# ScalarE instead of VectorE makes the normalised rows of the first FFN

### Which function is being tuned?

```python
def _layernorm(x, axis=-1, eps=1e-05):
    m = jnp.mean(x, axis=axis, keepdims=True)
    v = jnp.var(x, axis=axis, keepdims=True)
    return (x - m) / jnp.sqrt(v + eps)
...
        scores = jax.nn.softmax(xf @ gate_w.T, axis=-1)
        biased = scores + gate_b
        _, idx = lax.top_k(biased, K)
        w = jnp.take_along_axis(scores, idx, axis=-1) * ROUTER_SCALE
...
    x = x + 0.5 * _L0_ffn_ref(_layernorm(x), ...)
    x = x + _L0_attn_ref(_layernorm(x), ...)
    x = x + 0.5 * _L0_ffn_ref(_layernorm(x), ...)
```

### What does the change do?

For the first FFN, VectorE only turns the mean into minus the mean times the inverse root, in place. ScalarE then makes each row tile as scale times x plus bias, in the same slots, after its own wait for the buffer. The second FFN and attention keep VectorE for this.

```diff
--- before.py
+++ after.py
@@ -411,6 +411,7 @@
         init_done, cast_done, moved, w_hi = sem("init_done"), sem("cast_done"), sem("moved"), sem("w_hi")
         wa_ready, we_ready, w2_ready, ws_ready, lnf_done = (
             sem(k) for k in ("wa_ready", "we_ready", "w2_ready", "ws_ready", "lnf_done"))
+        scale_done = sem("scale_done")
         norm, route, xsum, tabs = Tick(sem("norm")), Tick(sem("route")), Tick(sem("xsum")), Tick(sem("tabs"))
         xn_done, xna_done, xh_done, lg_done, sl_done = (sem(k) for k in ("xn_done", "xna_done", "xh_done", "lg_done", "sl_done"))
         upto_done = sem("upto_done")
@@ -755,6 +756,20 @@
                     act_fn(ws_h[:], wsf[:, 0:O_OUT], ACT.Copy).then_inc(w_hi, 1)
 
             def prep(i, name):
+                if name in ("norm0", "norm1") and i < B:
+                    h, k = int(name[-1]), xn_no(i)
+                    m, r = mv[i % 4], ri[i % 4]
+                    if h == 0:
+                        act.wait_ge(scale_done, i + 1)
+                        if scattered_by(i, k):
+                            act.wait_ge(scattered[k], scattered_by(i, k))
+                        else:
+                            act.wait_ge(init_done, 2)
+                    for t in range(4 * h, 4 * h + 4):
+                        last = act_fn(xn[k][:, t * XW:t * XW + D - 1], xtile(i, t)[:, 0:D - 1], ACT.Identity,
+                                      scale=r[:, t:t + 1].bitcast(F32), bias=m[:, t, 0:1])
+                    last.then_inc(xn_done, 1)
+                    return
                 if name in ("split0", "split1"):
                     h = int(name[-1])
                     u = use["xt", i, h]
@@ -1022,6 +1037,14 @@
                 elif name in ("norm0", "norm1"):
                     h = int(name[-1])
                     k = xn_no(i)
+                    if i < B:
+
+                        if h == 0:
+                            m, r = mv[mv_of["prep", i] % 4], ri[mv_of["prep", i] % 4]
+                            dve.wait_ge(norm.sem, norm_at["prep", i])
+                            v.scalar_tensor_tensor(m[:, :, 0], m[:, :, 0], -1.0, r[:].bitcast(F32), ALU.mult, ALU.mult)\
+                                .then_inc(scale_done, 1)
+                        return
                     if h == 0:
                         if scattered_by(i, k):
                             dve.wait_ge(scattered[k], scattered_by(i, k))
```

### Where does the old version spend its time?

One profiled execution on the slowest core, in us unless ns is written; L12 is line 12 of the kernel. 1 busy time (PEld: TensorE's weight loads), 2 busy tenths in 40 slices (PEclk: granted clock), 3 DMA queues, 4 the chain that ended last, 5 costly groups with the idle time before them and its releaser, 6 DMA issues.

```text
span 1121.7 us, 20999 instructions
## 1 busy us (share of the span) xinstructions
PE 959.5 (86%) x6008; PEld 856.3 (76%) x6008; DVE 799.8 (71%) x2461; ACT 643.4 (57%) x1219; POOL 545.2 (49%) x552
## 2 busy tenths in 40 slices
PE   2756579989999899999999999999998988799940
PEld 1546468989998777877878787878878888799940
DVE  5887888665578677798887878786667765455853
ACT  4222146546776678576767676867455555477720
POOL 1177655540277437760505050505052677777772
PEclk9877799999999999999999999999899999899985
DMA  9311233234455211110101010101212333433765
GB/s 373 123 47 53 88 89 105 93 118 135 125 166 147 74 43 45 50 38 3 38 3 37 1 39 1 39 1 39 58 44 58 84 92 87 126 111 109 235 200 188
DMA packets 65150, 98.24 MB, mean 88 GB/s; under 512 B 14000, under 2 KB 48432, under 8 KB 64368
## 3 DMA queue, kind: packets, MB, share of 16 engines
q1 hardware_dynamic: 47760, 61.34, 17.7%
q0 software_dynamic: 17280, 35.56, 10.1%
HBM read 51.36 MB, written 49.48 MB: 90 GB/s over the span
## 4 chain that ended last, share of the span: by engine, by line
PE 64%; DVE 17%; issue 7%; ACT 5%; POOL 3%; DMA 2%; SPq 2%; POOLq 0%; DVEq 0%; ACTq 0%
PE accs L509 4%; PE rp L509 4%; PE rp L623 4%; PE accs L511 4%; PE accs L510 4%; PE rp L510 4%; PE rp L511 4%; PE rp L625 4%; PE rp L624 4%; PE m L515 3%; PE rp L567 3%; PE rp L568 3%; PE rp L613 3%; POOL ys L1388 3%; PE accs L641 3%
## 5 line engine op out<-in xcount | busy, mean ns | idle before, releaser
L1364 POOL DMA_INDIRECT xs<-xn,idx x256 | 259.2, 1013 | 378.8 <-DVE idx L1111 278.0
L1409 POOL DMA_INDIRECT yg<-ys,row x128 | 131.7, 1029 | 113.2 <-DMA ys<-yo 66.9
L1388 POOL DMA_INDIRECT ys<-v_lf,ids x156 | 150.9, 967 | 65.1 <-issue 43.6
L1215 DVE TENSOR_TENSOR es_l<-rp,es_h 128x256 fp32r<-128x256 f32 x156 | 65.9, 422 | 119.3 <-ACT u L817 118.9
L898 ACT ACTIVATE ua<-rp 128x1024 f32<-128x1024 f32 x64 | 65.5, 1024 | 119.6 <-PE rp L511 118.6
L623 PE MATMUL rp<-wb,es_h 128*128 x312 | 115.3, 369 | 9.4 <-issue 7.7
L808 ACT ACTIVATE es_h<-rp 128x256 fp32r<-128x256 f32 x156 | 59.6, 383 | 107.5 <-PE rp L625 101.8
L509 PE MATMUL accs<-a_h,v_h 128*128 128x512 f32 x256 | 105.6, 413 | 6.4 <-DVE gate L1324 4.5
L511 PE MATMUL accs<-a_l,v_h 128*128 128x512 f32 x256 | 102.7, 401 | 0.0
L510 PE MATMUL accs<-a_h,v_l 128*128 128x512 f32 x256 | 102.4, 400 | 0.0
L625 PE MATMUL rp<-wb,es_h 128*128 x312 | 101.9, 327 | 0.0
(11 more groups left out here) (211 smaller groups left out, 2848.5 us busy)
## 6 DMA issues: line engine op xcount, KB each, us to landing
xld<-xs SPq DMA_DIRECT2D x78, 130.0 KB
xld<-xs SPq DMA_DIRECT2D x78, 128.0 KB
ys<-yo SPq DMA_DIRECT2D x78, 128.0 KB, 2.1
yz<-ys SPq DMA_DIRECT2D x32, 256.0 KB, 4.3
X<-x SPq DMA_DIRECT2D x8, 512.0 KB, 16.6
xs<-xn,idx POOLq DMA_INDIRECT x256
out<-X SPq DMA_DIRECT2D x16, 256.0 KB, 3.1
ys<-v_lf,ids POOLq DMA_INDIRECT x156, 2.5
```

The costliest lines, as they stand in the source:

```text
L1364: gp.indirect_dma_start(out=xs[g.k], out_offset=at, in_=xn_tile(i, t, g.width), in_offset=None)\
L1388: gp.indirect_dma_start(out=ys[TILES[f][m][0].k], out_offset=at, in_=tile(leaving(m), k), in_offset=None)\
L1409: gp.indirect_dma_start(out=yg[:, at % 4, q, j, :], out_offset=None, in_=ys[g.k], in_offset=place)\
```

### How long did it take before?

| what | value |
|---|---|
| median of 3 runs | 1121.58 us (1121.55 to 1123.42) |
| the profiled execution | 1123.53 us, span in the profile 1121.7 us |
| PE busy | 959.5 us (86%) |
| DVE busy | 799.8 us (71%) |
| ACT busy | 643.4 us (57%) |
| POOL busy | 545.2 us (49%) |

### Faster or slower?

Run time went up by 0.71%.

The kernel with the change took 1129.77 us (median of 5 runs, 1129.21 to 1132.56), against 1121.55 us of the kernel before in the same comparison: a ratio of 1.0071, 95% interval 1.0054 to 1.0087. It became slower by about 8 us. The profiled execution took 1129.21 us, its span 1127.4 us.

The account below looks back on a forecast made before the run. The routing loop, about 21 us a batch, was taken as limited by GpSimd's 20.2 us of scatters. Three 0.5 us gains offset the first batch's 1.5 us; 1 us net beside experts gave 1120.5 us, range 1116.5 to 1124.0.

Parts of the forecast that it names:

- the price of a tile: First FFN's normalised rows: one row tile on ScalarE takes 0.30 to 0.32 us, so eight take some 2.4 us.
- Batch 0: First batch: ScalarE makes its eight tiles before the 2.55 us cast of expert weights, so the splits come about 1.5 us later.
- The loop of a batch: Routing ahead of the experts, about 21 us a batch: up to 0.8 us off, counted as about 0.5.
- The bound of GpSimd's scatters: Sixteen scatters take 20.2 us a batch, with only 0.3 us more of waiting, so the loop can't get much shorter.
- The three gains of 0.5 us: Routing loop's gains, set against the first batch's 1.5 us loss, leave the start of the experts where it was.
- VectorE's relief: Last three batches, beside experts: may be worth 1 us net, as the first expert layer is mostly TensorE's.
- ScalarE's holding up of the experts' splits: Beside experts, ScalarE waits for VectorE's scale, 1.2 us for each of four halves; nothing won elsewhere gives about 1126.

### Why was the prediction wrong?

The prediction was 1120.5 us in a range of 1116.5 to 1124.0; the measured time is 1129.77.

**The main cause of the slower kernel is batch 0.** Ahead of its rows VectorE works on the expert weights and TensorE and ScalarE wait for it. Before, VectorE made these eight tiles while ScalarE cast the weights. With the change ScalarE makes the tiles (3.18 us), then casts, then splits the transposes: the first split came 3.16 us later, counted from VectorE's work on the weights, the first residual sum 2.9 us and the last scatter of the first group 2.7 us. With batch 0 alone put back on VectorE the kernel took 1.0016 times the time before (1.0003 to 1.0029) instead of 1.0071 (1.0054 to 1.0087); with batch 0 alone on ScalarE it took 1.0062 (1.0043 to 1.0081). With the whole change but ScalarE's casts behind the splits, 2.44 of the 3.16 us at the split were back; the same move in the kernel before gave 0.3 us there and no measurable difference in time (0.9993, 0.9972 to 1.0013). That the move shortens the changed kernel as a whole isn't shown: 1.0040 (1.0014 to 1.0066) overlaps with 1.0071.

**The step that failed first: the price of a tile.** The prediction put one tile at 0.30 to 0.32 us by a line through two other ScalarE operations, of 64 and 512 elements, and eight at 2.4 us. Measured: 0.48 us for one (476 to 494 ns), 3.18 us for eight, 0.39 from start to start. The two operations on the line had fixed numbers as scale and bias; this one reads both from columns in memory. The Trainium skill, "ScalarE: Activation LUTs", section "What ACT_TABLE_LOAD costs", says that a ScalarE activation with immediate scale and bias takes 186 ns plus 0.833 ns an element, each per-partition operand about 93 ns more, and that neighbours overlap by about 93 ns. Our estimate from these figures for 127 elements is 478 ns and 385 ns from start to start, and the trace agrees: 480 ns, and (3.18 - 0.48) / 7 = 0.386 us.

**Batch 0.** The prediction saw that the rows would stand ahead of the cast, and said that the splits come about 1.5 us later. They came 3.16 us later: the mechanism was right and the term less than half of what it should have been. It didn't follow from the prediction's own price either: before, the first split starts as the cast ends (18.70 + 2.55 = 21.25), so eight tiles of 2.4 us in all ahead of the cast give about 2.4 us. The dearer tiles are the rest.

**The loop of a batch.** Predicted were 0.5 us off each of three batches. At the dearer tile price the rows end 3.98 us after the start of VectorE's difference instead of 4.06, so almost nothing is left. From the first residual sum to the fifth 0.6 us were won back, no more than this stretch differs between runs in which these batches are unchanged (90.4 to 91.1 us). With batches 1 to 4 alone on ScalarE the time didn't change (1.0005, 0.9988 to 1.0022). The bound of GpSimd's scatters that the prediction named was there: the first group's 64 scatters took 83.6 us with the change and 83.8 before, so whatever the first batch loses arrives at the experts. The three gains of 0.5 us that the prediction set against it had no room. In that run with batches 1 to 4 alone the fifth residual sum came 1.7 us earlier, and yet the last of these scatters came 2.0 us later (0.9 of them already at the first) and TensorE waited 3.7 us for the first expert rows.

**Beside the experts.** The prediction put VectorE's relief there at 1 us to the good, and named ScalarE's holding up of the experts' splits only as the way to a slower kernel. This is what happened: ScalarE waited 0.98 us for the scale and made tiles for 1.65 us before the next copy of an expert tile, which before ran beside VectorE's tiles; VectorE waited 2.40 us for it. Between batch 4 and batch 7 the trace lost 2.8 us. Not all of that is ScalarE's queue: with batch 0 alone on ScalarE the same stretch lost 1.1 us, though VectorE made all the rows in it. From 150 to 170 us the granted clock is 1.00 in both traces where VectorE makes all rows, and 0.91 in the change and in that run. With batches 5 to 7 alone on ScalarE the kernel took 1.0035 (1.0016 to 1.0053).

**What stays open.** Batch 0 costs 2.9 us where it happens, but the ratios with and without it differ by 0.55%, about 6 us. The base may be a part of that: the kernel before had medians of 1121.55 and 1123.08 us in these two comparisons, and the two medians with the change (1129.77) and with batch 0 put back (1124.71) are 5.1 us apart. In the run with batch 0 alone on ScalarE the delay grew from 4.1 to 5.9 us between 226 and 260 and was 7.4 by 831, in work that isn't changed. The traces put this where TensorE's granted clock is low. It is 0.50, the 1.2 GHz level, at 247 to 249 us in the kernel before, ahead of which TensorE worked 0.93 of 2 us, and at 261 to 263 in the run with batch 0 alone, where it had worked 0.27 of 2 us at 257 to 259. Later it is 0.59 to 0.55 at 823 to 827 in that run, and 0.50 at 855 to 857 in the kernel before; past both the delay is 6.7 us. In the kernel before with only the casts moved the clock is 0.50 twice, at 249 to 251 and at 259 to 261, and its delay grew there by 2.5 us (0.6 to 3.1), with no measurable difference in its time. In the profiled execution of the change the delay grows there by only 0.1 to 0.5 us. So whether a late start moves these stretches to dearer places or they wander from run to run isn't shown: the kernel before itself ranged from 1118.35 to 1126.71 us.

### What carries over to other kernels?

Before moving work to an engine with a lower busy share, look at what that engine does in the very stretch where the work is needed: two engines that worked side by side become one queue, and everything behind it is late. Price the operation by its operands too, not by its size alone: here a small ScalarE operation with scale and bias read from memory took 0.48 us, where a line through two others by size gave 0.31. And ask what the gain can reach: a faster loop ahead of an engine that is busy without a gap, as GpSimd was with its scatters, ends no earlier. A stage that occurs once, ahead of everything, can weigh more than the same stage in the seven batches after it: 1.0062 times the time before for batch 0 alone, 1.0016 for the other seven.

### What did the runs show that was not expected?

A 128 x 127 tile costs 0.48 us on ScalarE and 0.34 us on VectorE, in a row 0.39 and 0.26 us (2.13 us for eight on VectorE, 3.18 on ScalarE). The stretches in which TensorE's granted clock is 0.50 fall at other places of the work from one trace to the next, and in the run with batch 0 alone they lie where the delay jumps.
